# Shared buffers with early loads, and the v row of an empty node added by TensorE in the turning of the message

**Profile.** The page is one execution under the profiler, slowest core; times in us unless marked ns, Lnnn a source line. Parts: engine busy times, 40 slices in busy tenths (PEclk is TensorE's granted clock), DMA queues, the critical chain, the costliest instruction groups (busy, mean ns, idle before and its releaser), DMA issues. The chain is left out here.

```text
span 1250.6 us, 26594 instructions
## 1 busy us (share of the span) xinstructions
PE 1095.2 (88%) x7190; PEld 842.0 (67%) x7191; DVE 909.2 (73%) x1987; ACT 814.8 (65%) x2874; POOL 799.4 (64%) x835
## 2 busy tenths in 40 slices
PE   4999956999999999999999999968893599999992
PEld 3777734667766666676767676647882588888882
DVE  5687458899999999999999999959776323222230
ACT  3344400788888888898888888614573466666661
POOL 4677667777777777777777777108541356666661
PEclk9999976899999999999999999989895699999996
DMA  8333458888888888888888888248125634343444
GB/s 237 110 135 106 143 157 243 243 244 233 247 237 244 235 235 243 245 238 234 239 242 240 236 244 237 72 153 312 64 86 158 204 56 63 64 63 63 67 63 120
DMA packets 131579, 220.52 MB, mean 176 GB/s; under 512 B 24900, under 2 KB 89580, under 8 KB 131400
## 3 DMA queue, kind: packets, MB, share of 16 engines
q0 software_dynamic: 48832, 138.49, 41.1%
q1 hardware_dynamic: 82632, 80.63, 20.7%
HBM read 188.00 MB, written 34.25 MB: 178 GB/s over the span
## 5 line engine op out<-in xcount | busy, mean ns | idle before, releaser
L642 POOL DMA_INDIRECT KV<-kv,ixs x464 | 473.1, 1020 | 152.2 <-issue 114.0
L658 ACT ACTIVATE KV<-KV,WS 128x65 f32<-128x65 f32 x1728 | 434.0, 335 | 17.9 <-ACT RR L704 14.7
L771 PE MATMUL ps_o<-KV,PM 128*128 128x260 f32 x928 | 253.6, 396 | 22.2 <-DVE PM L890 15.8
L752 PE MATMUL ps_qe<-Q,PT 128*128 x1392 | 201.6, 284 | 5.7 <-DVE PT L858 5.1
L771 PEld LDWEIGHTS ps_o<-KV,PM 128*128 128x128 f32 x928 | 159.3, 191 | 62.6 <-DVE PM L890 31.7
L752 PEld LDWEIGHTS ps_qe<-Q,PT 128*128 128x128 bf16 x1392 | 137.0, 100 | 53.0 <-issue 10.1
L776 PE MATMUL ps_o<-ACC,ident 128*128 x464 | 157.6, 421 | 0.6 <-ACT ACC L684 0.6
L879 DVE TENSOR_TENSOR KV<-KV,ps_qe 128x512 f32<-128x512 f32 x232 | 149.6, 675 | 0.2
L872 DVE TENSOR_TENSOR KV<-KV,ps_u 128x1024 f32<-128x1024 f32 x116 | 140.1, 1208 | 10.2 <-DMA KV<-kv,ixs 10.2
L885 DVE TENSOR_REDUCE S<-KV 128x16 f32<-128x1024 f32 x116 | 138.8, 1197 | 1.1
L1549 POOL DMA_INDIRECT acc<-YG,DX x56 | 89.2, 1593 | 77.5 <-issue 47.3
(11 more groups left out here) (298 smaller groups left out, 1648.4 us busy)
## 6 DMA issues: line engine op xcount, KB each, us to landing
dlb<-dl_rows SPq DMA_DIRECT2D x116, 128.0 KB
W<-in_f_W_dram SPq DMA_DIRECT2D x16, 512.0 KB, 6.1
tyb<-ty_rows SPq DMA_DIRECT2D x116, 64.0 KB
KV<-kv,ixs POOLq DMA_INDIRECT x464
kv<-kvb SPq DMA_DIRECT2D x25, 258.0 KB, 2.5
xs_rows<-xs SPq DMA_DIRECT2D x25, 256.0 KB, 2.6
VB<-kv SPq DMA_DIRECT2D x5, 650.0 KB, 8.3
X<-in_x_dram SPq DMA_DIRECT2D x5, 640.0 KB, 8.9
```

Of the source, the lines that this page charges most:

```text
L642: pool.indirect_dma_start(kv[:, c % KR, n, :], None, d["kv"], bass.IndirectOffsetOnAxis(ap=T["ixs"][:, c % KR, n:n + 1], axis=0)).then_inc ...
L658: m = a.activation(part, part, ACT.Copy, scale=W[:, c % 2, s * H + h:s * H + h + 1])
L752: m = pe.matmul(T["ps_qe"][:, p % 3, k, :], T["PT"][:, h, (p % 2 * 2 + k) * P:(p % 2 * 2 + k + 1) * P], T["Q3"][:, bass.ds(at + n * C, C)] ...
L771: m = pe.matmul(T["ps_o"][:, p % RO, 0:A], PM[:, p // 2 % 2, p % 2 * 2 + k, :], kv[:, c % KR, 2 * x + k, C:KVW], start=(k == 0), stop=False)
```

**Old kernel.**

| stage or event | from the trace |
|---|---|
| edges end, combining begins | 829.3 |
| first product of combining starts, last pass of the products starts | 843.1, 929.9 |
| last logits are multiplied, choice of experts begins | 945.4, 946.5 |
| routing begins | 955.1 |
| experts begin | 989.3 |
| busy in 800 to 820: PE, DVE, ACT; DMA share | 18.7, 15.5, 4.8 us; 0.01 |
| busy in 850 to 870: PE, DVE, ACT, POOL | 17.0, 18.8, 9.5, 16.3 us |
| busy in 910 to 930: PE, DVE, ACT, POOL | 19.7, 15.5, 14.9, 9.5 us |
| granted clock in 850:870, 870:890, 890:910, 910:930, 930:950 | 1.00, 0.99, 0.84, 1.00, 0.60 |
| GpSimd on v rows: mask x4, add x4 | 9.6, 11.9 us |
| ScalarE, one 128x256 scaling | 0.60 us |

**Task.**

```python
xn = layernorm(x)
# branch 1: attention over the edges, softmax over the edges of one destination
agg  = segment_sum(w[:, :, None] * V[src], dst)
deg  = segment_sum(ones, dst)
msgs = where(deg[:, None, None] > 0, agg, V)      # a node without edges keeps its own v row
gnn  = layernorm(msgs.reshape(N, 256) @ Wo + bo + xn)
# branch 2: linear attention with q, k = elu + 1, 8 heads
mix  = ((q @ context) * D_inv) @ Wproj + bproj
x = x + gnn + mix
# experts: top 2 of 8, hidden size 512
xf = layernorm(x); gate = softmax(xf @ gate_w + gate_b)
out = x + sum over chosen e of gate_e * (gelu(xf @ W1[e] + b1[e]) @ W2[e] + b2[e])
```

**Modification.**

`KV` and `Q3` (queries in three bf16 parts) now stay allocated to the end, and the later stages' buffers are views of them. The v rows, the transposed queries and the weights of combining are loaded at the end of the edge block. The first two experts' weights are loaded at the end of combining, the others in routing, and the wait for them stands at the head of the experts. The block-diagonal context `MB` is made at the end of the projection. In combining, ScalarE writes a v row times its mask into `EMP`, VectorE the message into `MS`, and TensorE multiplies both by the identity into the same sum.

```diff
@@ projection, vector, at its end
+            q(v.tensor_scalar(T["iota_i"][:, :], T["iota_i"][:, :], 5, None, ALU.logical_shift_right))
+            q(v.tensor_copy(T["BD"][:, :], T["iota_i"][:, :]))
+            q(v.tensor_copy(T["head_f"][:, :], T["head_i"][:, :]))
+            q(v.tensor_scalar(T["BD"][:, :], T["BD"][:, :], T["head_f"][:, 0:1], None, ALU.is_equal))
...
+            for a in range(2):
+                q(v.tensor_tensor(T["MB"][:, a, 4 - 4 * a:4 - 4 * a + P], T["CTX"][:, a, 0:P], T["BD"][:, :], ALU.mult))
+                q(v.tensor_scalar(T["MB"][:, a, a * P:a * P + 4], T["BD"][:, ::MD], T["CTX"][:, a, P:P + 1], None, ALU.mult))
@@ edges, sync, at its end
+            sp.wait_ge(s_qe, 2 * NG)
+            sp.dma_start(T["Wo"], d["g_Wo"].rearrange("(k p) n -> p k n", p=P)).then_inc(s_cl, 16)
...
+            sp.dma_start(T["QT"], d["qt"].rearrange("a p n -> p a n")).then_inc(s_cl, 16)
+            sp.wait_ge(s_pw, (NCH - 2) * CP)
+            sp.dma_start(T["VB"], d["kv"][:, C:KVW].rearrange("(t p) c -> p t c", p=P)).then_inc(s_cl, 16)
+            sp.wait_ge(s_cl, 16 * 7)
@@ new functions
+def first_weights(sp, T, d, s_w, e):
+    w1 = T["W1"][:, e * W1C:(e + 1) * W1C]
+    sp.dma_start(w1[:, 0:2 * HID]..., d["f_W1"][e]...).then_inc(s_w, 16)
+    sp.dma_start(w1[:, 2 * HID:W1C], d["f_b1"][e]...).then_inc(s_w, 16)
+def second_weights(sp, T, d, s_w, e):
+    sp.dma_start(T["W2"][...], d["f_W2"][e]...).then_inc(s_w, 16)
+    sp.dma_start(T["B2"][...], d["f_b2"][e:e + 1, :].broadcast_to([P, C])).then_inc(s_w, 16)
@@ combining, sync
-                sp.dma_start(chunk(VB, c), d["kv"][n0:n1, C:KVW].rearrange("(t p) c -> p t c", p=P)).then_inc(s_vt[c], 16)
-                sp.dma_start(QT[:, :, n0:n1], d["qt"][:, :, n0:n1].rearrange("a p n -> p a n")).then_inc(s_xr[c], 16)
                 for n, t in enumerate((Y, X)):
                     sp.dma_start(chunk(t, c), d["xs"][n0:n1, n * C:(n + 1) * C].rearrange("(t p) c -> p t c", p=P)).then_inc(s_xr[c], 16)
...
+            sp.wait_ge(s_am, NT)
+            sp.wait_ge(s_t, NT)
+            for e in range(EARLY):
+                second_weights(sp, T, d, s_w, e)
+                first_weights(sp, T, d, s_w, e)
+            rows_out(NC_ - 1)
+            table_out(NC_ - 1)
@@ combining, gpsimd
-                pool.tensor_tensor(by_head(chunk(VB, c)), by_head(chunk(VB, c)), spread(T["iz"], c, D + 1), ALU.mult).then_inc(s_pv, 1)
-                pool.wait_ge(s_pv, 2 * c - 1)
-                pool.tensor_tensor(chunk(acc3, c), chunk(acc3, c), chunk(VB, c), ALU.add).then_inc(s_pv, 1)
@@ combining, vector (BD and MB leave; rank, LT, onesb, keep, row_real and row_pad go behind the loop over tiles)
             def message(t):
-                wait(v, s_pv, 2 * (t // CT_))
-                v.tensor_tensor(VB[:, t, 0:C].rearrange("p (h d) -> p h d", h=H), ...
+                wait(v, s_t, t - 2)
+                v.tensor_tensor(T["MS"][:, t % 3, :].rearrange("p (h d) -> p h d", h=H), ...
@@ combining, scalar
+            def empty_rows(t):
+                wait(a, s_t, t - 2)
+                a.activation(T["EMP"][:, t % 3, :].rearrange("p (h d) -> p h d", h=H), VB[:, t, :].rearrange("p (h d) -> p h d", h=H)[:, :, 0:D],
+                             ACT.Copy, scale=T["iz"][:, t, 0:1]).then_inc(s_ie, 1)
+            a.wait_ge(s_iz, 1)
+            empty_rows(0)
+            empty_rows(1)
             turned(0)
             for i in range(NT + GL + 1):
+                if i + 2 < NT:
+                    empty_rows(i + 2)
@@ combining, tensor
             def mix(i):
-                pe.wait_ge(s_xr[i // CT_], 48)
...
+                pe.wait_ge(s_ie, i + 1)
                 for k in range(2):
-                    pe.transpose(ps_t2[:, i % 2, k * P:(k + 1) * P], VB[:, i, k * P:(k + 1) * P], T["ident"][:, :])
+                    pe.matmul(ps_t2[:, i % 2, k * P:(k + 1) * P], T["MS"][:, i % 3, k * P:(k + 1) * P], T["ident"][:, :], start=True, stop=False)
+                    pe.matmul(ps_t2[:, i % 2, k * P:(k + 1) * P], T["EMP"][:, i % 3, k * P:(k + 1) * P], T["ident"][:, :], start=False, stop=True)
@@ routing, sync
-            for e in range(NEXP):
-                ... W1, b1, W2, B2 of expert e
-            sp.wait_ge(s_w, 64 * NEXP)
+            for e in range(EARLY, NEXP):
+                second_weights(sp, T, d, T["expert_weights"], e)
+                first_weights(sp, T, d, T["expert_weights"], e)
@@ experts, at the head of scalar, tensor and vector
+            a.wait_ge(T["expert_weights"], 64 * NEXP)
```

More of the change, by code:

```diff
@@ L54 @@
 UE = 4
+EARLY = 2
 NSLOT = NTILE * SLOTS
@@ L567, in phase_edges @@
     s_bl = [sem(f"ed_breaks{h}") for h in range(2)]
-    (s_ix, s_oh, s_u, s_qe, s_ku, s_mu, s_sc, s_pm, s_wv, s_pw, s_o, s_acc, s_rs, s_ld, s_wd, s_ot) = (sem("ed_" + n) for n in
+    (s_ix, s_oh, s_u, s_qe, s_ku, s_mu, s_sc, s_pm, s_wv, s_pw, s_o, s_acc, s_rs, s_ld, s_wd, s_ot, s_cl) = (sem("ed_" + n) for n in
         ("indices", "onehots", "relations", "queries", "modified", "multiplied", "scores", "placements", "weighted", "placed", "products",
-         "added", "rescaled", "loads", "weighted_by_vector", "type_onehots"))
+         "added", "rescaled", "loads", "weighted_by_vector", "type_onehots", "loads_for_combine"))
     (s_t1, s_t2, s_t3, s_t4, s_ez, s_sm, s_fr, s_ex, s_lr, s_w) = (sem("sm_" + n) for n in
@@ L1021, in _ @@
             drain(NCH + 1)
+def first_weights(sp, T, d, s_w, e):
+    w1 = T["W1"][:, e * W1C:(e + 1) * W1C]
+    sp.dma_start(w1[:, 0:2 * HID].rearrange("p (k n) -> p k n", k=2), d["f_W1"][e].rearrange("(k p) n -> p k n", p=P)).then_inc(s_w, 16)
+    sp.dma_start(w1[:, 2 * HID:W1C], d["f_b1"][e].rearrange("(k p) -> p k", p=P), allow_slow_non_contiguous=True).then_inc(s_w, 16)
+def second_weights(sp, T, d, s_w, e):
+    sp.dma_start(T["W2"][:, e * HC * C:(e + 1) * HC * C].rearrange("p (k n) -> p k n", k=HC),
+                 d["f_W2"][e].rearrange("(k p) n -> p k n", p=P)).then_inc(s_w, 16)
+    sp.dma_start(T["B2"][:, e * C:(e + 1) * C], d["f_b2"][e:e + 1, :].broadcast_to([P, C])).then_inc(s_w, 16)
 def phase_combine(nc, sem, T, d):
-    s_wo, s_wp, s_gw, s_i, s_v, s_cb, s_iz, s_pv, s_ms, s_as = (sem("cb_" + n) for n in
-        ("message_weights", "mix_weights", "gate_weights", "iota", "vector", "context_blocks",
-         "empty_nodes", "empty_added", "messages", "mix_scaled"))
+    s_i, s_v, s_iz, s_ie, s_ms, s_as = (sem("cb_" + n) for n in
+        ("iota", "vector", "empty_nodes", "empty_rows", "messages", "mix_scaled"))
     s_am, s_t, s_tc, s_pr, s_q, s_sq1, s_a1, s_rc1, s_yn, s_yg, s_res, s_sq2, s_a2, s_rc2, s_xf, s_xt, s_gt, s_gc, s_gp, s_e = (sem("cb_" + n) for n in
@@ L1035, in phase_combine @@
     INV, ST2, AG2, INV2, GL = 2, 4, 5, 6, 7
-    s_vt, s_xr = ([sem(f"cb_{n}{c}") for c in range(NC_)] for n in ("v_rows", "q_and_residual_rows"))
+    s_xr = [sem(f"cb_residual_rows{c}") for c in range(NC_)]
+    s_w = T["expert_weights"]
     X, QT, ACC, Y, VB = (T[n] for n in ("X", "QT", "ACC", "Y", "VB"))
@@ L1058, in nodes, with rows_out, table_out @@
                 n0, n1 = c * CT_ * P, (c + 1) * CT_ * P
-                sp.dma_start(chunk(VB, c), d["kv"][n0:n1, C:KVW].rearrange("(t p) c -> p t c", p=P)).then_inc(s_vt[c], 16)
-                sp.dma_start(QT[:, :, n0:n1], d["qt"][:, :, n0:n1].rearrange("a p n -> p a n")).then_inc(s_xr[c], 16)
                 for n, t in enumerate((Y, X)):
                     sp.dma_start(chunk(t, c), d["xs"][n0:n1, n * C:(n + 1) * C].rearrange("(t p) c -> p t c", p=P)).then_inc(s_xr[c], 16)
[L1063 to L1070, removed]
+            for c in range(NC_):
                 nodes(c)
-            for c in range(NC_):
+            def rows_out(c):
                 sp.wait_ge(s_res, (c + 1) * CT_)
                 sp.dma_start(d["acc"][c * CT_ * P:(c + 1) * CT_ * P, :].rearrange("(t p) c -> p t c", p=P), chunk(X, c)).then_inc(s_xt, 16)
+            def table_out(c):
                 sp.wait_ge(s_xf, (c + 1) * CT_)
                 sp.dma_start(d["xtab"][c * CT_ * P:(c + 1) * CT_ * P, :].rearrange("(t p) c -> p t c", p=P), chunk(Y, c)).then_inc(s_xt, 16)
+            for c in range(NC_ - 1):
+                rows_out(c)
+                table_out(c)
+            sp.wait_ge(s_am, NT)
[5 more added lines that the diff above has]
+            table_out(NC_ - 1)
             sp.wait_ge(s_xt, 32 * NC_)
@@ L1144, in noted @@
                 v.wait_ge(s_v, at[key])
[L1146 to L1150, removed]
             def message(t):
-                wait(v, s_pv, 2 * (t // CT_))
-                v.tensor_tensor(VB[:, t, 0:C].rearrange("p (h d) -> p h d", h=H), acc3[:, t, :].rearrange("p (h d) -> p h d", h=H)[:, :, 0:D],
+                wait(v, s_t, t - 2)
+                v.tensor_tensor(T["MS"][:, t % 3, :].rearrange("p (h d) -> p h d", h=H), acc3[:, t, :].rearrange("p (h d) -> p h d", h=H)[:, :, 0:D],
                                 dn[:, t, :].unsqueeze(2).broadcast_to([P, H, D]), ALU.mult).then_inc(s_ms, 1)
```

(73 more changed lines are left out.)

86 lines of the change are left out of this document (11 added, 75 removed).

**After the run.** The kernel now needs 1.0% less time.

The changed kernel takes 1239.64 us, median of 4 runs (1236.24 to 1242.35), against 1250.91 us before: ratio 0.990, 95% interval 0.988 to 0.992. That is 11.3 us less; 8.6 were predicted (from 1251.1 to 1242.5, range 1235 to 1250).

The account below looks back on a forecast made before the run. TensorE was taken to set combining's pace once loads are in, with loads setting its start; in routing, weight loading ended last. Sum: 1251.1 - 2 (combining) - 7.5 (weights) + 1 (blocks) = 1242.6; predicted 1242.5 us, range 1235 to 1250.

Parts of the forecast that it names:

- Weights, loading for six experts instead of eight in routing: Routing: 34 us of loading becomes about 25.5, ending together with route arithmetic; about 7.5 us gained.
- Start of combining, TensorE no longer waiting for loads: Start of combining: the 10.2 us wait for the first chunk goes; first product at about 833 instead of 843.1, 10 us gained.
- TensorE's extra passes in turning the message: Combining's tiles: eight f32 passes add 0.8 us a tile, pace near 4.08; products take 92 to 95 us against 86.8.
- The path to 1254 us: Strongest opposite case: TensorE pays the full 20 us in turning, start gives 10, weights 7; chance of slower 0.08.
- ScalarE's masks fit beside TensorE: Combining: ScalarE's masking, about 0.6 us a tile on top of 2.6, fits under the 4.08 us pace.
- Combining in all: Combining: last product starts 2 to 5 us earlier, less a possibly slower start; 2 us gain taken.
- Blocks made in the projection: End of the projection: making blocks there may cost 1 us.

**Why the prediction was right, and where its terms were off.**

The main cause of the 11.3 us is that two experts' weights are loaded ahead of routing: the stretch from the start of routing to the experts fell from 33.9 to 25.7 us, 8.2 less. With all eight asked for in routing it took 32.1 us and the kernel 1248.0 instead of 1239.8. The rest of the gain is combining, 6.0 us shorter in the trace (126.1 to 120.1). These make 14.2 us. The experts took 2.3 and 3.7 us longer in the two traces of the changed kernel than in the one before (263.6 and 265.0 against 261.3), which is about the 2.9 us that are missing, though the start of combining scatters by more than that (825.1 and 829.0 us in these two). About 1.7 us of it are a stretch of 4 us at a granted clock of 0.57, behind a wait of TensorE of 2.4 us for gathered rows; both traces of the changed kernel have it, and the one before, where that wait was 1.6 us, has not. Why the wait is longer was not tried, and the prediction had no term for it.

The number was close in part by luck. The prediction took too much gain at the start and far too much loss in the tiles, charged 1 us for blocks made elsewhere, and knew nothing of the experts; these errors went both ways.

- **Weights, loading for six experts instead of eight in routing: predicted 7.5 us, measured 8.2.** Before, loading ended last in routing. Now weights and route arithmetic end almost together, as foreseen, and the experts begin 0.7 us after the arithmetic instead of 8.9. Of the 8.2 us, 6.4 are the earlier loads; the order of the loads, their new buffers and the place of the wait give the other 1.8 together.
- **Start of combining, TensorE no longer waiting for loads: predicted 10 us, measured 7.9.** The first product came 13.8 us into combining before, and 5.9 us now. I had put it at 833, 3.7 us in, and left out part of the chain of sums, first message and turning ahead of it. With loads put back to the start of combining the kernel took 8.0 us more.
- **TensorE's extra passes in turning the message: predicted 5 to 8 us lost between first and last product, measured 1.8 (87.6 to 89.4).** This is the term that was mis-sized most. I had divided 2.02 us by the experts' 16 passes and got 0.126, but those 2.02 us hold the end of the last pass as well, and part of them ran at a lower granted clock (0.86 between 998 and 1001 us). From the start of a later group of 16 to the start of the next operation it was 1.79 us (1002.51 to 1004.30), 0.11 a pass, and a pass of the message took 0.11 too. So the pace is 3.96 us, not 4.08, and my own count of tiles (24 at that pace, less 6.0 us that the first 7 and the last 2 do not need) then gives 89.0 us, against 89.4 measured. The 86.8 us that I compared it with ran to the last product with `Wo`; to that with `WP`, where the changed kernel was read, it was 87.6.
- **The path to 1254 us, by which TensorE pays 20 us in full, did not come.** The extra passes do cost about 15 us against a kernel that adds nothing (combining 120.1 us against 104.7, the kernel 1239.8 against 1223.5). But the kernel before did not run at 3.28 us a tile throughout. At that pace its products would have taken about 73 us by the same count, an estimate, and they took 87.6. TensorE stood idle for 7.6 of the 47 us behind the first product, waiting for VectorE while GpSimd was at the v rows, and its granted clock was 0.84 between 890 and 910. Most of the price was paid out of that lost time.
- **ScalarE's masks fit beside TensorE: right.** Written and not added, they cost nothing (1223.5 us against 1225.5 without them).
- **Combining in all: predicted 2 us, measured 6.0.** The gain at the start was 2 us smaller than I thought, the loss in the tiles 3 to 6 us smaller, and I had taken the lowest value that the terms left, for a slow start. The mechanism held; the term that was mis-sized is the loss.
- **Blocks made in the projection, taken as 1 us lost:** not measured by themselves; the start of combining scatters by 5 us, so this stays open.

What the prediction did not see is that its terms do not add up one by one. GpSimd's chunk operations and late loads each kept TensorE from starting, and either alone was enough. With loads early and GpSimd masking five tiles at a time, the first product came 16.7 us into combining, combining took 125.9 us, as long as before, and the kernel 1244.0. With TensorE adding and loads late, in the kernel before, it took 1256.9, 5.9 more than before. Of early loads and adding on TensorE neither alone shortens combining; together they do. So against adding on GpSimd five tiles at a time, adding on TensorE gains 4.2 us with early loads, and loses 5.9 in the kernel before.

Nor is TensorE the place for that sum. With one more VectorE operation a tile (0.47 us) and one-pass transposes, the kernel took 1226.4 and 1225.0 us in two series, 13 to 15 less than the changed one. VectorE waited 32.6 us for TensorE in the changed kernel; that was the room for it. GpSimd could have kept the work too: tile by tile instead of five tiles at a time it took 1226.6 us, although it then spent 36.1 us on 25 tiles instead of 23.9 on 20.

**What to carry to other kernels.**

- Read what TensorE waits for after the one wait that a change removes: early loads were worth 8 to 10 us with the adding on TensorE, 6.6 with it on VectorE, and left combining as long as before (125.9 us against 126.1) beside GpSimd's chunk operations.
- Take the time of one pass from start to start. A group's duration holds the end of its last pass; divided by 16 it gave 0.126 us here where the stream ran at 0.11.
- Put small additions on the engine that idles in the steady stretch, here VectorE, and not on the one that sets the pace there. A transpose that becomes an accumulating f32 multiplication costs twice the passes, and twice again for the second operand.
- Work that an engine does "in the background" should be cut to pieces shorter than its neighbour's slack: with masking and adding in GpSimd operations of 0.7 us the kernel took 15 to 17 us less than with ones of 2.4 to 4 us, part of which is VectorE's own first chunk that went with them.

**What the runs showed of the hardware.**

VectorE operations with two inputs in SBUF stood still beside a long GpSimd operation. With loads early and GpSimd masking and adding five tiles at a time, the message went from 0.40 to 2.36 us beside a 2.37 us GpSimd operation, and two operations of one element a partition from 0.22 to 2.61 us beside one of 2.99. An operation with one input in PSUM kept its 0.41 us in the same stretch. GpSimd is held too: its 2.99 us addition took 4.07 beside VectorE's chunk operations. The Trainium skill, "GPSIMD Engine Reference", section Specifications, says that the SBUF interfaces are shared with VectorE, with contention for VectorE instructions that have two SBUF inputs; the trace agrees. In it a short one was held for nearly the whole length of a long GpSimd operation (2.36 of 2.37 us).

A transposed block of 128x128 in f32 took 0.11 us in the stream (two in 0.22), and as an f32 multiplication by the identity 0.22 (two in 0.45), both at a granted clock of 1.00. The Trainium skill, "TensorE: Matmul & The Clock Gate", section Terms, calls the transpose mode four times faster for f32; here it is twice.
